# Products of an adjacency matrix with two-part operands: three matmuls of 256 columns, or one of 512 and one of 256 into two sums

### Which function is being tuned?

```python
def _L0_gnn_ref(input, A, W):          # W: one factor per column
    hidden = input * W
    return A @ hidden

x = x + _L0_gnn_ref(_layernorm(x), adj, W)      # x: 3327 x 256, adj: 3327 x 3327
x = x + _L0_ffn_ref(_layernorm(x)[None], W1, b1, W2, b2, Wg, bg)[0]   # 8 experts, the best 2 of each row
```

### What was edited?

The products of a block are two matmuls: the high part of adj with both parts of `hid` (512 columns, into both halves of the sum), and the low part of adj with the high part of `hid` (256 columns, into the second half). The residual multiplies both halves by W and the scale in place, with W repeated by a broadcast, and adds first the second half and then the first to x.

```diff
@@ residual @@
-                    nc.vector.scalar_tensor_tensor(acc[s][:, 0, :], acc[s][:, 0, :], 1.0 / (S_ADJ * S_HID),
-                                                   wrow[:, :], ALU.mult, ALU.mult).then_inc(x1a, 1)
-                    dve.wait_ge(x1a, i + 1)
+                    nc.vector.scalar_tensor_tensor(acc[s][:, :, :], acc[s][:, :, :], 1.0 / (S_ADJ * S_HID),
+                                                   wrow[:, :].rearrange("p (z d) -> p z d", z=1)
+                                                   .to_broadcast((P, 2, D)), ALU.mult, ALU.mult).then_inc(x1a, 1)
+                    dve.wait_ge(x1a, 2 * i + 1)
+                    nc.vector.tensor_tensor(xin[:, s, :], acc[s][:, 1, :], xin[:, s, :], ALU.add).then_inc(x1a, 1)
+                    dve.wait_ge(x1a, 2 * i + 2)
                     nc.vector.tensor_tensor(xin[:, s, :], acc[s][:, 0, :], xin[:, s, :], ALU.add).then_inc(x1b, 1)
@@ product @@
-                        for n, (av, hv) in enumerate(((0, 0), (0, 1), (1, 0))):
-                            last = nc.tensor.matmul(acc[s][:, 0, :], adjT[:, g % NBUF, av, b * P:(b + 1) * P],
-                                                    hid[:, blk, hv, :], start=(blk == 0 and n == 0),
-                                                    stop=(blk == NT - 1 and n == 2), skip_group_check=True)
+                        nc.tensor.matmul(acc[s][:, :, :], adjT[:, g % NBUF, 0, b * P:(b + 1) * P],
+                                         hid[:, blk, :, :], start=(blk == 0), stop=False, skip_group_check=True)
+                        last = nc.tensor.matmul(acc[s][:, 1, :], adjT[:, g % NBUF, 1, b * P:(b + 1) * P],
+                                                hid[:, blk, 0, :], start=False, stop=(blk == NT - 1),
+                                                skip_group_check=True)
```

### Where does the old version spend its time?

The page is one execution under the profiler, slowest core; times in us unless marked ns, Lnnn a source line. Parts: engine busy times, 40 slices in busy tenths (PEclk is TensorE's granted clock), DMA queues, the critical chain, the costliest instruction groups (busy, mean ns, idle before and its releaser), DMA issues. The chain is left out here.

```text
span 694.8 us, 18906 instructions
## 1 busy us (share of the span) xinstructions
PE 634.1 (91%) x5340; PEld 523.8 (75%) x5341; DVE 476.9 (69%) x1243; ACT 307.0 (44%) x563; POOL 288.7 (42%) x301
## 2 busy tenths in 40 slices
PE   1797999999999999999809989999999999999992
PEld 1687998989989899999708757777777777776771
DVE  5766788787887866575644775776777667676772
ACT  4736676666667634334203333333333333333331
POOL 3755564655556431312220334344344434443343
PEclk9999999999999999999958999999999999999997
DMA  8578787787877764655143444344344434445442
GB/s 285 172 251 289 243 293 260 258 287 248 298 246 278 251 224 163 202 184 144 39 154 47 73 63 69 63 61 69 60 61 75 71 59 61 76 67 66 61 61 30
DMA packets 84204, 103.54 MB, mean 149 GB/s; under 512 B 46093, under 2 KB 76363, under 8 KB 80843
## 3 DMA queue, kind: packets, MB, share of 16 engines
q1 hardware_dynamic: 71834, 84.72, 40.4%
q0 software_dynamic: 12064, 17.18, 13.9%
q10 hardware_dynamic: 272, 1.20, 0.7%
HBM read 74.36 MB, written 22.71 MB: 140 GB/s over the span
## 5 line engine op out<-in xcount | busy, mean ns | idle before, releaser
L823 PE MATMUL acc<-hid,adjT 128*128 128x256 f16 x2028 | 249.5, 274 | 0.0
L823 PEld LDWEIGHTS acc<-hid,adjT 128*128 128x128 f16 x2028 | 198.2, 99 | 22.1
L1120 PE MATMUL tp<-adj_in,w1s 128*128 128x256 f16 (+1 forms) x1488 | 161.8, 266 | 3.0 <-issue 3.0
L1120 PEld LDWEIGHTS tp<-adj_in,w1s 128*128 x1488 | 138.5, 98 | 25.6 <-issue 4.8
L688 DVE SCALAR_TENSOR_TENSOR adjT<-tp,adjT 128x640 f16<-128x640 f32 (+1 forms) x156 | 113.8, 730 | 62.2 <-ACT adjT L428 61.5
L1135 PE MATMUL acc<-w2s,hid 128*128 x456 | 149.9, 379 | 1.7 <-issue 1.7
L1002 POOL DMA_INDIRECT out_dram<-adj_in,zi x62 | 98.7, 1592 | 110.0 <-issue 81.4
L428 ACT ACTIVATE adjT<-tp 128x640 f16<-128x640 f32 (+1 forms) x156 | 97.8, 627 | 65.4 <-PE tp L808 65.0
L1031 DVE SCALAR_TENSOR_TENSOR adj_in<-tp,b1t 128x512 f32<-128x512 f32 x124 | 83.8, 689 | 60.2 <-PE tp L1120 54.5
L1137 PE MATMUL acc<-w2s,hid 128*128 x456 | 124.3, 273 | 0.0
L808 PE MATMUL tp<-ident,adj_in 128*128 128x128 f32 x676 | 102.2, 278 | 23.1 <-DMA adj_in<-in_adj_dram 13.3
(11 more groups left out here) (124 smaller groups left out, 470.9 us busy)
## 6 DMA issues: line engine op xcount, KB each, us to landing
adj_in<-in_adj_dram SPq DMA_DIRECT2D x24, 1663.5 KB, 8.9
wst<-in_L_ffn_W_dram SPq DMA_DIRECT2D x32, 512.0 KB, 4.0
hid<-in_L_ffn_b_dram SPq DMA_DIRECT2D x31, 128.0 KB, 3.5
out_dram<-xin SPq DMA_DIRECT2D x26, 128.0 KB, 2.6
xin<-in_x_dram SPq DMA_DIRECT2D x25, 128.0 KB
x_rows<-w1s POOLq DMA_DIRECT2D x7, 260.0 KB, 5.5
adj_in<-in_adj_dram SPq DMA_DIRECT2D x1, 1455.6 KB, 8.2
x_rows<-x_rows ACTq DMA_DIRECT2D x4, 260.0 KB, 4.9
```

Of the source, the lines that this page charges most:

```text
L823: last = nc.tensor.matmul(acc[s][:, 0, :], adjT[:, g % NBUF, av, b * P:(b + 1) * P], hid[:, blk, hv, :], start=(blk == 0 and n == 0), stop ...
L1120: last = nc.tensor.matmul(h_ps[c // 2][:, c % 2, slots], w, xT[:, s, xv, k, slots], start=(k == 0 and n == 0), stop=(k == KD - 1 and n == 2))
```

### How fast was the old version?

| what | us |
|---|---|
| median of 3 runs | 694.87 (694.48 to 696.02) |
| the profiled execution | 696.52, its span 694.8 |
| TensorE matmul, busy | 634.1 (91%) |
| VectorE, busy | 476.9 (69%) |
| products L823, 2028 matmuls, busy | 249.5 |
| stretch 200 to 300: TensorE, VectorE busy | 99.98, 73.10 |
| stretch 300 to 370: TensorE, VectorE busy | 49.39, 37.14 |

### What did the forecast say?

In the loop over 26 row tiles TensorE runs almost without gaps, but VectorE's queue sets the end in 14 tiles. 694.9 + 10.3 + 0.7 - 0.5 = 705.4 us; predicted 705.0, range 701.5 to 707.5.

### Did it help?

New time over old: 1.011, so slower.

The changed kernel took 702.65 us (median of 5 runs, 701.46 to 703.07) against 694.87 before: ratio 1.011, 95% interval 1.0094 to 1.0126, so 7.8 us slower. Its profiled execution took 702.79 us, with a span of 701.0. Over the span TensorE's matmuls are busy for 631.1 us (634.1 before) and VectorE for 494.1 (476.9 before).

What follows compares the result with a forecast made beforehand.

Steps and rivals of the forecast that it cites:

- TensorE waits for VectorE's low part: Row-tile loop, group 4's transposes: TensorE waits about 0.29 us, last in 14 tiles; any longer residual lengthens it once per tile.
- The residual becomes 0.71 us longer: VectorE's residual, each tile: 0.25 us more for the 512-column multiply, 0.46 more for a second addition with its gap.
- Charged to 14 to 15 tiles, 10.3 us: Tiles with GpSimd's weight subtraction: the longer residual is paid in 14 to 15 of 16, 10.3 us in all.
- 0.7 for the last tile: Last tile, before the routing tables: nothing hides the longer residual, so it adds 0.7 us.
- In tiles without subtraction the residual hides: Tiles after the weights: the comparison falls towards 0.16 us, freeing some 1.6 us, so the longer residual costs nothing.
- The new matmul form saves 0.5 us: TensorE's blocks: fewer, longer matmuls win a few ns each, only in tiles not waiting for VectorE; 0.5 us in all.
- The strongest way to the other side: Row-tile loop: comparison absorbs VectorE's delay, only TensorE's saving remains, about 694 us; chances given: faster 0.05, within 0.2% 0.06.

### Why was the prediction right?

The prediction was 705.0 us (701.5 to 707.5), slower with a chance of 0.89; measured were 702.65. The main cause is the one it named, and the runs show it: VectorE's longer residual stands, in program order, between a comparison that ends with GpSimd's weight subtraction and the low part that TensorE's transposes wait for. With the products changed alone (and the second half of the sum left out of the output) the kernel took 691.52 us; with the residual of the change as well, 702.65: 11.1 us for the residual.

*That TensorE waits for VectorE's low part (the operation that writes the low float16 part of adj, after which the transposes may reuse its buffer) in the tiles with weight subtraction, and any lengthening is paid there once per tile.* Right. The wait went from 0.29 to 1.17 us, in 15 tiles instead of 14, and a tile from 12.22 to 12.92 us. With the three matmuls of before and the long residual a tile took 12.94. The wait grew by more than the tile; part of it is that TensorE arrives earlier, for with the products changed alone the wait was 0.45 us already.

*The residual becomes 0.71 us longer (0.25 for the wider multiplication, 0.46 for the second addition).* Right: the multiplication takes 0.70 instead of 0.43, the addition brings 0.46 with its gap, and the low part starts 0.72 later after the residual's first operation.

*Charged to 14 to 15 tiles, 10.3 us; 0.7 for the last tile.* Right: 10.5 in the trace over 15 tiles, and 0.74 at the last.

*In tiles without subtraction the residual hides, since the comparison falls to 0.16 us.* Right: late tiles went from 11.98 to 11.92. The stronger proof is a pair of runs that gave VectorE's two mark operations (the comparison and the sum of its two halves) at most one SBUF input each, so that they ran beside GpSimd's subtraction (0.16 us instead of 1.8). The changed kernel then took 687.68 us, 15.0 less, with the same long residual, and the kernel before 692.49, 2.3 less. The Trainium skill states this rule in "SBUF — State Buffer", section "Who interferes with whom": a VectorE instruction with two SBUF inputs contends with a GpSimd instruction that reads SBUF, and the port pair that the two engines share is an exclusive lock, where the order of issue decides which of them blocks. The traces agree: the comparison started behind the subtraction (206.82 and 206.44) and ended 0.03 us after it (208.60 and 208.57), and with one input moved to PSUM it no longer waited.

*The new matmul form saves 0.5 us.* This term was mis-sized. The products changed alone saved 3.3 us (691.52 against 694.83); with 3.3 in its place the sum of the prediction, 705.4 us, would be 702.6. In the loop the pair saves only about 0.06 us in a tile that doesn't wait, 0.52 in all in the changed kernel, as the prediction had it. The greater part lies behind the loop, where the prediction did not look: before, TensorE stood idle for 2.40 us in the experts' loop with no cause that the profile shows, and its next 48 matmuls took 7.08 us instead of 5.40, with a granted clock of 0.75 as a mean of that stretch. The gap is in all three traces with three matmuls per block (2.14 to 2.40 us; in two of them with the slow matmuls) and is at most 0.29 us there in the four with the pair. From the first expert matmul to the end it was 323.8 us before and 319.6 after. In these seven traces, one execution of each kernel, the gap thus goes with the matmul form; why is not shown. The kernel before loads instructions in 20 packets and the changed one in 18, so the place of the code in the instruction stream is a candidate, but 416 empty instructions added to the changed kernel brought neither the packets nor the gap back (701.56 us). The traces don't support the candidate either: no packet of the instruction queues moved within the gap. In the kernel before, with the gap from 414.7 to 417.1 us, the nearest stand between 411.5 and 412.0 and between 418.0 and 418.5. How often the executions without a profile have the gap isn't known either: the traces give back 4.2 us there, the medians 3.3 in all, and 16 executions of the kernel before spread from 692.25 us, at a mean granted clock of 0.979, to 699.49 at 0.970.

*The strongest way to the other side: since the comparison ends with GpSimd whenever it starts, it takes up VectorE's delay, and about 694 us is left.* It did not come, for the reason given: the residual stands behind the comparison (208.75 after 208.60), not ahead of it.

### What carries over to other kernels?

When work moves between engines, price it where it stands in the program order of the engine that receives it: VectorE was busy for 69% of the span, and yet 0.72 us more cost nearly 0.72 us in each tile where another engine waited for the next instruction in its queue. Before taking such a queue as given, look in it for a small instruction that lasts as long as a neighbour's large one; freeing that one was worth 15.0 us in the changed kernel, twice what the change lost, but only 2.3 in the kernel before, where the shorter residual left less to wait for. And compare the stages that the change doesn't touch, too: the traces differ by 4.2 us in the experts' stage, against 10.5 in the loop's tiles.

### What did the runs show of the hardware?

A VectorE operation of 128x16 elements took 1.78 us with both inputs in SBUF beside GpSimd's subtraction of 2.13 us, and 0.16 us with one input in PSUM beside a subtraction of 2.14 us. With both inputs in SBUF it also took 0.16 us in a late tile, where no subtraction ran. A gap of 2.40 us in TensorE's work was followed by a stretch of 6.9 us at a mean granted clock of 0.75, after which it was 1.00 again, while a gap of 2.14 us at the same place in another kernel was followed by 48 matmuls at the usual 5.41 us.
